# Two experts added on TensorE and six in DRAM, where it was one and seven

## The chip, the cores and the metric

The kernel runs on one core of a Trainium2 chip. The metric is the device time of one execution in microseconds. Times within the profile are counted from the start of the profiled span. An expert's number e runs from 0 to 7.

## What is computed

A vision tower of one block on 16 images of 96x96: patches are projected to 37 tokens of 256 features an image (592 tokens in all), a band attention with 16 heads follows, and then a mixture of eight experts in which each token goes to its two best experts, each with room for 93 tokens. Only the last part is touched:

```
h = h + attention(layernorm(h))
x = layernorm(h); gates = softmax(x @ router_w + router_b)
buf[e, slot] = x[token]                              # up to 93 tokens for each e
hid = gelu(buf @ w1[e] + b1[e])                      # 256 -> 1024
y[e] = hid @ w2[e] + b2[e]                           # 1024 -> 256
out = h + sum over e of gate[token, e] * y[e, slot of the token]
```

## The kernel before

Every engine has a program written out by hand, and semaphores order them. Tokens lie in five tiles (`TILES`): four of 128 rows and one of 80. `p_sb` holds, for each token tile and each expert, the one-hot of the token's slot (128 tokens x 8 x 93).

In the expert stage TensorE runs, for each e, `up(e)` (32 matmuls, L1180) and `down(e)` (24 matmuls, L1196: hidden and w2 are each split into a high and a low fp32r part). The order on TensorE is `up(0), transpose_p(0), up(1), slot_gate_rows, transpose_p(1), down(0), slot_gate_cols`, then `up(e+1), down(e)` for e from 1, and a last `combine`. ScalarE applies Gelu (L546), makes the high part of w2 (L507), multiplies the bias by the slot's gate (`gate_b2`, L534) and copies the transposed one-hots out of PSUM (`copy_pT`, L512). VectorE splits the hidden activations (L824, L826), makes half of the low part of w2 (L832) and the gated result `y_sb` (L851, two buffers, e even and odd). GpSimd makes the other half of the low part of w2 (`low_w2`, L385).

The results of experts come together in two ways. For the first `FAR` = 7 experts, GpSimd issues `add_y(e)` (L395): an indirect DMA that adds the 96 rows of `y_sb` into the DRAM tensor `sums`, which SyncE had filled with the residual h (L295). Each waits for `y_gated` of its expert and for the DMA of the one before (`y_added`); between them stand the `low_w2` of later experts in GpSimd's queue. For the last `NEAR` = 1 expert, VectorE splits y into `y_hi` and `y_lo` (L857, L859), and TensorE multiplies them by the transposed one-hot `pT_sb` into PSUM banks 0 to 2 (`combine`, L1207: five tiles x two parts = ten matmuls). `pT_sb` comes from `transpose_p` (L1077), in two rounds: tiles 0 to 3 through one PSUM bank after `up(0)`, tile 4 after `slot_gate_rows` (L1087), which finds gate and token number of each slot with ten matmuls of 372 columns. `slot_gate_cols` (L1095) turns these into columns, after ScalarE's copies (L553).

At the end SyncE waits for all DRAM adds (L303), reads `sums` back into `h_sb` in three parts (L305: 256, 256 and 80 tokens). VectorE adds PSUM to each part (L863) once the part is in and TensorE has signalled `y_final`, and SyncE writes it out (L309).

Of the kernel before, what the change touches and what calls it, by code (L numbers as in the profile page):

```python
# [9 lines left out]
TOKENS = IMAGES * SEQ  # L10
D = 256
# [4 lines left out]
PAIRS = HEADS * HD // 128  # L16
EXPERTS, HIDDEN = 8, 1024
HC = HIDDEN // 128
CAP = -(-TOKENS * 5 // (EXPERTS * 4))
SLOTS = EXPERTS * CAP  # L20
HALF_SLOTS = SLOTS // 2
EMB_ROWS = SEQ + 2
TILES = [(s, min(128, TOKENS - s)) for s in range(0, TOKENS, 128)]
NT = len(TILES)
# [9 lines left out]
C_ID, C_TRI, C_ONE, C_SLOT, C_EXP, C_ML, C_MR, C_EPS, C_TOK, C_SPARE, C_END = 0, 128, 256, 384, 480, 488, 600, 712, 720, 730, 736  # L34


NEAR = 1
FAR = EXPERTS - NEAR
ROWS = 96
PARTS = 2 * EXPERTS + 2  # L40


def build(nc, patches, wT, emb, emb_sel, consts, wq, wk, wv, bqk, bv, wo, bo, rw, rb, w1, b1, w2, b2, sums, out):
    f32, f32r, bf16, u32 = mybir.dt.float32, mybir.dt.float32r, mybir.dt.bfloat16, mybir.dt.uint32
    ALU, ACT, AX = mybir.AluOpType, mybir.ActivationFunctionType, mybir.AxisListType
    ctx = ExitStack()
    with ctx:
# [6 lines left out]
        at = [base]  # L54
# [7 lines left out]
        def sb(name, shape, dt, offset=None):  # L62
            n_bytes = 2 if dt == bf16 else 4
            for n in shape[1:]:
                n_bytes *= n
            return nc.alloc_sbuf_tensor_at(name, shape, dt, offset=region(n_bytes) if offset is None else offset)
# [7 lines left out]
        r_qk = region(4 * 2 * PAIRS * TOKENS)  # L74
# [15 lines left out]
        qT_sb = sb("qT_sb", [128, PAIRS, TOKENS], f32, r_qk)  # L90
        kT_sb = sb("kT_sb", [128, PAIRS, TOKENS], f32, r_qk + 4 * PAIRS * TOKENS)
        p_sb = sb("p_sb", [128, NT, EXPERTS, CAP], f32r, r_qk)
        pT_sb = sb("pT_sb", [CAP, TOKENS], f32r, r_qk + 4 * PAIRS * TOKENS)
        e_sb = sb("e_sb", [W3, 2, 2, 4, W3], f32, r_e)
        eT_sb = sb("eT_sb", [W3, 2, 2, 4, W3], f32, r_e + 4 * 16 * W3)
        x_hi = sb("x_hi", [128, NT, D], f32r, r_e)
# [4 lines left out]
        xe_sb = sb("xe_sb", [128, DC, EXPERTS, CAP], f32, r_ot)  # L101
        y_at = r_ot + 4 * DC * SLOTS
        y_sb = sb("y_sb", [ROWS, 2, D], f32, y_at)
        y_hi = sb("y_hi", [CAP, D], f32r, y_at + 4 * 2 * D)
        y_lo = sb("y_lo", [CAP, D], f32r, y_at + 4 * 4 * D)

        hidden_hi = sb("hidden_hi", [128, 2, HC, CAP], f32r, y_at + 4 * 6 * D)
        hidden_lo = sb("hidden_lo", [128, 2, HC, CAP], f32r, r_v + EXPERT_BYTES)
# [45 lines left out]
        gate_parts = sb("gate_parts", [128, NT, PARTS], f32r)  # L154
# [11 lines left out]
        bank = [ctx.enter_context(nc.psum_tensor(f"bank{i}", [128, 512], f32)) for i in range(8)]  # L166

        ident = const_sb[:, C_ID:C_ID + 128]
# [56 lines left out]
        LOGIT_COLS, COUNT_COLS = slice(0, EXPERTS), slice(EXPERTS, 2 * EXPERTS)  # L225
        XE_BANKS = [[0, 1], [2, 7]]
        P_BANK, GATE_BANKS = 6, [3, 2]
        P_ROUNDS = [(0, 1, 2, 3), (4,)]
        UP_BANKS, HIDDEN_BANKS, DOWN_BANKS = [4, 7], [0, 1], [5, 6]

        def lnT_bank(i):
# [82 lines left out]
        def _(pool):  # L314
# [73 lines left out]
            def add_y(e):  # L388
                pool.wait_ge(y_gated, e + 1)
                if e == 0:  # L390
                    pool.wait_ge(row_at_ready, 1)
                    pool.wait_ge(sums_set, 16 * NT)
                else:
                    pool.wait_ge(y_added, 16 * e)
                pool.indirect_dma_start(sums[:, :], bass.IndirectOffsetOnAxis(ap=row_at[:, e:e + 1], axis=0),  # L395
                                        y_sb[:, e % 2, :], None, compute_op=ALU.add).then_inc(y_added, 16)
# [4 lines left out]
            for e in range(2, EXPERTS):  # L401
                add_y(e - 2)
                low_w2(e)
            add_y(FAR - 1)

        @block.scalar
        def _(act):
# [98 lines left out]
                    cs = slice(k * HC // 2, (k + 1) * HC // 2)  # L506
                    act.activation(w2_hi[e % 2][:, cs, :], w2_sb[e][:, cs, :], ACT.Copy).then_inc(w2_hi_ready, 1)  # L507

            def copy_pT(r):
                s, n = TILES[P_ROUNDS[r][0]][0], sum(TILES[t][1] for t in P_ROUNDS[r])  # L510
                act.wait_ge(p_T, r + 1)
                act.activation(pT_sb[:, s:s + n], bank[P_BANK][0:CAP, 0:n], ACT.Copy).then_inc(pT_ready, 1)  # L512

            high_x(3)
            std_of(NT + 4)
# [21 lines left out]
            for e in range(EXPERTS):  # L537
                for q in range(2):
                    act.wait_ge(up_mm, 2 * e + q + 1)
                    if e >= 1:  # L540
                        act.wait_ge(hidden_ready, 2 * (e - 1) + q + 1)
                    else:
                        act.wait_ge(xe0_ready, q + 1)
                    for k in range(4):
                        c = 4 * q + k
                        act.activation(bank[HIDDEN_BANKS[q]][:, k * CAP:(k + 1) * CAP],  # L546
                                       bank[UP_BANKS[q]][:, k * CAP:(k + 1) * CAP], ACT.Gelu, bias=b1_sb[:, e, c:c + 1]).then_inc(gelu_ready, 1)
                if e < len(P_ROUNDS):
                    copy_pT(e)
                if e == 1:  # L550
                    for half in range(2):
                        act.wait_ge(gate_mm, half + 1)
                        act.activation(gate_rows[:, 4 * half:4 * half + 4, :],  # L553
                                       bank[GATE_BANKS[half]][0:PARTS, 0:HALF_SLOTS].rearrange("p (e c) -> p e c", e=4),
                                       ACT.Copy).then_inc(gate_rows_ready, 1)
                if e >= 2:
                    gate_b2(e - 1)
                if e + 1 < EXPERTS:
                    high_w2(e + 1)
                if e == 1:  # L560
                    gate_b2(0)
# [3 lines left out]
        def _(dve):  # L565
# [274 lines left out]
            for e in range(EXPERTS):  # L840
# [11 lines left out]
                                         b2_sb[:, e, :], ALU.mult, ALU.add).then_inc(y_gated, 1)  # L852
                if e + 2 < EXPERTS:
                    low_w2(e + 2)
            dve.wait_ge(y_gated, EXPERTS)
            last_y = y_sb[0:CAP, (EXPERTS - 1) % 2, :]
            dve.tensor_copy(y_hi[:, :], last_y).then_inc(y_hi_ready, 1)  # L857
            dve.wait_ge(y_hi_ready, 1)
            dve.tensor_tensor(y_lo[:, :], last_y, y_hi[:, :].bitcast(f32), ALU.subtract).then_inc(y_ready, 1)  # L859
            for i, (t, m, s, n) in enumerate(OUT_PARTS):  # L860
                dve.wait_ge(sums_in[i], 16)
                dve.wait_ge(y_final, i + 1)
# [5 lines left out]
        def _(pe):  # L868
# [199 lines left out]
                                      start=t == 0 and part is x_hi, stop=t == NT - 1 and part is x_lo)  # L1068
                    last.then_inc(dispatch_mm, 1)

            def transpose_p(r):
                if r:
                    pe.wait_ge(pT_ready, r)
                at = 0
                for t in P_ROUNDS[r]:
                    n = TILES[t][1]
                    last = pe.transpose(bank[P_BANK][0:CAP, at:at + n], p_sb[0:n, t, FAR, :].bitcast(f32), ident[0:n, 0:n])  # L1077
                    at += n
                last.then_inc(p_T, 1)

            def slot_gate_rows():
                pe.wait_ge(slot_ready, NT)
                pe.wait_ge(gate_lo_ready, 1)
                pe.wait_ge(token_no_ready, 1)
                for half in range(2):
                    for t, (s, n) in enumerate(TILES):
                        last = mm(bank[GATE_BANKS[half]][0:PARTS, 0:HALF_SLOTS], gate_parts[0:n, t, :],  # L1087
                                  p_sb[0:n, t, 4 * half:4 * half + 4, :].rearrange("p e c -> p (e c)"),
                                  start=t == 0, stop=t == NT - 1)
                    last.then_inc(gate_mm, 1)  # L1090

            def slot_gate_cols():
                pe.wait_ge(gate_rows_ready, 2)
                for e in range(EXPERTS):
                    last = pe.transpose(bank[GATE_BANKS[0]][0:CAP, e * PARTS:(e + 1) * PARTS], gate_rows[:, e, :],  # L1095
                                        ident[0:PARTS, 0:PARTS])
                last.then_inc(gate_T, 1)
# [85 lines left out]

            def down(e):
                if e == 1:
                    pe.wait_ge(pT_ready, len(P_ROUNDS))
                if e >= 2:
                    pe.wait_ge(y_gated, e - 1)
                for c in range(HC):
                    if c % (HC // 2) == 0:  # L1190
                        k = c // (HC // 2)
                        pe.wait_ge(hidden_ready, 2 * e + k + 1)
                        pe.wait_ge((w2_lo0_ready, w2_lo1_ready)[k], e + 1)
                    hi, lo = hidden_hi[:, e % 2, c, :], hidden_lo[:, e % 2, c, :]
                    for k, (x, w) in enumerate(((hi, w2_hi[e % 2]), (hi, w2_lo[e]), (lo, w2_hi[e % 2]))):
                        last = mm(bank[DOWN_BANKS[e % 2]][0:CAP, 0:D], x, w[:, c, :],  # L1196
                                  start=c == 0 and k == 0, stop=c == HC - 1 and k == 2)
                last.then_inc(down_mm, 1)

            def combine(e):  # L1200
                pe.wait_ge(y_ready, e - FAR + 1)
                if e == FAR:
                    pe.wait_ge(xe0_ready, 2)
                for t, (s, n) in enumerate(TILES):
                    for part in (y_hi, y_lo):

                        last = mm(bank[t // 2][0:n, (t % 2) * D:(t % 2 + 1) * D], pT_sb[:, s:s + n], part[:, :],  # L1207
                                  start=e == FAR and part is y_hi and t % 2 == 0,
                                  stop=e == EXPERTS - 1 and part is y_lo and (t % 2 == 1 or t == NT - 1),
                                  skip_group_check=True)  # L1210
                    if e == EXPERTS - 1 and (t % 2 == 1 or t == NT - 1):
                        last.then_inc(y_final, 1)

            up(0)
            transpose_p(0)
# [5 lines left out]
            for e in range(1, EXPERTS):  # L1221
                if e + 1 < EXPERTS:
                    up(e + 1)
                down(e)
            combine(EXPERTS - 1)


def constants():
# [61 lines left out]
```

## Time and profile before

| what | us |
|---|---|
| median of 3 runs (202.49 to 202.68) | 202.67 |
| the profiled execution's own time | 202.78 |
| span of the profiled execution | 201.0 |
| TensorE busy (matmul) | 186.9 |
| VectorE busy | 122.0 |
| ScalarE busy | 100.2 |
| GpSimd busy | 86.4 |
| granted TensorE clock, mean | 0.988 of full speed |

A matmul's end is modelled, and consecutive matmuls overlap, so the distance from start to start says what one costs on a busy TensorE. The chain of work that ended last tells which wait is the last one at each place; the timeline tells where an engine sat idle, and in brackets what released it.

### The profile page before, as it was taken

How to read it: one execution, taken by the hardware profiler on the slowest of the kernel's cores; microseconds unless marked ns; L12 is line 12 of the kernel's file. 1: busy time of each engine (PE TensorE's matmuls, PEld its weight loads, DVE VectorE, ACT ScalarE, POOL GpSimd, SP SyncE). 2: the span in 40 equal slices, each digit the busy share in tenths (PEclk: the TensorE clock that was granted, in tenths of full speed). 3: DMA queues.
4: the chain of work that ended last, by engine and by line, in shares of the span. 5: the costliest groups of instructions: out<-in, count | busy, mean ns of one | idle time of the engine just before them, and what ended most of it. 6: DMA issues, size and time to landing. Idle time of an engine off the chain costs nothing.

```text
span 201.0 us, 4224 instructions
## 1 busy us (share of the span) xinstructions
PE 186.9 (93%) x1587; PEld 164.2 (82%) x1587; DVE 122.0 (61%) x296; ACT 100.2 (50%) x353; POOL 86.4 (43%) x84
## 2 busy tenths in 40 slices
PE   7999899999998999989899999999999999999950
PEld 2676576689986988867688999999989999999940
DVE  0048699950036777787858768986467666655523
ACT  0160410036686566666886622833857665777300
POOL 1167367949404222345443122304134757495410
PEclk9999999999999999999999999999999999999995
DMA  5999991000000000094100019998009899220145
GB/s 191 367 387 345 333 375 35 0 0 3 0 2 3 0 3 2 0 330 140 70 39 3 0 27 382 302 384 284 2 3 315 261 322 382 42 36 3 16 97 168
DMA packets 16908, 28.41 MB, mean 141 GB/s; under 512 B 894, under 2 KB 12885, under 8 KB 16795
## 3 DMA queue, kind: packets, MB, share of 16 engines
q1 hardware_dynamic: 15408, 25.90, 37.5%
q0 software_dynamic: 1088, 1.32, 3.8%
q10 hardware_dynamic: 392, 0.92, 1.3%
q8 instruction: 13, 0.21, 0.5%
q14 instruction: 7, 0.06, 0.1%
HBM read 26.24 MB, written 1.90 MB: 140 GB/s over the span
## 4 chain that ended last, share of the span: by engine, by line
PE 61%; DVE 11%; ACT 10%; DMA 9%; issue 3%; SPq 2%; POOL 2%; DVEq 0%; POOLq 0%; ACTq 0%
PE bank L937 12%; PE bank L1180 12%; PE bank L1196 9%; ACT e_sb L454 7%; PE bank L1025 7%; DMA w_raw<-wv 6%; PE bank L1066 4%; PE bank L914 4%; PE bank L1006 3%; DVE w_hi L597 3%; PE bank L993 2%; DMA h_sb<-sums 2%; DMA sums<-y_sb,row_at 2%; DVE v_sb L619 1%; DVE neg_max L645 1%
## 5 line engine op out<-in xcount | busy, mean ns | idle before, releaser
L454 ACT ACTIVATE e_sb<-bank,neg_max 111x111 f32<-111x111 f32 (+1 forms) x96 | 31.7, 353 | 16.0 <-DVE neg_max L645 15.0
L353 POOL TENSOR_TENSOR e_sb<-e_sb,row_inv 111x444 f32<-111x444 f32 (+1 forms) x24 | 20.0, 843 | 39.1 <-DVE row_inv L664 39.1
L1180 PE MATMUL bank<-xe_sb,w 128*128 128x93 f32 x256 | 29.8, 275 | 0.0
L1180 PEld LDWEIGHTS bank<-xe_sb,w 128*128 128x128 f32 x256 | 29.2, 192 | 0.0
L385 POOL TENSOR_TENSOR w_lo<-w,w_hi 128x1024 fp32r<-128x1024 f32 x8 | 21.6, 2700 | 12.2 <-ACT w_hi L507 6.5
L937 PE MATMUL bank<-lnT_hi,w_hi 128*128 128x296 f32 x64 | 20.7, 324 | 1.2 <-DVE qT_sb L678 1.1
L507 ACT ACTIVATE w_hi<-w 128x1024 fp32r<-128x1024 f32 x16 | 16.0, 1050 | 9.4 <-PE bank L1196 9.4
L454 ACT ACTIVATION_READ_ACCUMULATOR e_sb<-bank,neg_max 111x1 f32 (+1 forms) x96 | 20.7, 216 | 0.0
L546 ACT ACTIVATE bank<-bank,b_sb 128x93 f32<-128x93 f32 x64 | 15.8, 313 | 6.8 <-PE bank L1180 6.8
L937 PE MATMUL bank<-lnT_hi,wqk_lo 128*128 128x296 f32 x64 | 19.2, 299 | 0.0
L395 POOL DMA_INDIRECT sums<-y_sb,row_at x7 | 11.2, 1595 | 18.5 <-DVE y_sb L851 11.0
L937 PE MATMUL bank<-lnT_lo,w_hi 128*128 128x296 f32 x64 | 19.0, 297 | 0.0
L1196 PE MATMUL bank<-w_hi,hidden_hi 128*93 128x256 f32 x64 | 18.4, 287 | 0.0
L1196 PE MATMUL bank<-w_lo,hidden_hi 128*93 128x256 f32 x64 | 18.0, 281 | 0.0
L1196 PE MATMUL bank<-w_hi,hidden_lo 128*93 128x256 f32 x64 | 18.0, 280 | 0.0
L335 POOL TENSOR_TENSOR wqk_lo<-w_raw,w_hi 128x512 fp32r<-128x512 f32 x8 | 12.3, 1564 | 6.3 <-DVE w_hi L597 6.3
L824 DVE CAST hidden_hi<-bank 128x372 fp32r<-128x372 f32 x16 | 8.7, 544 | 9.4 <-ACT bank L546 9.4
L880 PE MATMUL bank<-wT_sb,patches_sb 128*128 128x256 f32 (+1 forms) x60 | 14.3, 385 | 0.1
L937 PEld LDWEIGHTS bank<-lnT_hi,w_hi 128*128 128x128 f32 x64 | 12.0, 188 | 2.9 <-DVE qT_sb L678 1.5
L880 PEld LDWEIGHTS bank<-wT_sb,patches_sb 128*128 128x128 f32 (+1 forms) x60 | 10.5, 182 | 3.5 <-issue 0.8
L655 DVE COPY eT_sb<-bank 111x444 f32<-111x444 f32 (+1 forms) x24 | 12.6, 559 | 1.2 <-PE bank L993 1.2
L443 ACT ACTIVATE qT_sb<-bank,bqk_sb 128x296 f32<-128x296 f32 x9 | 4.6, 509 | 17.5 <-PE bank L937 17.5
(144 smaller groups left out, 451.0 us busy)
## 6 DMA issues: line engine op xcount, KB each, us to landing
w<-w SPq DMA_DIRECT2D x16, 1024.0 KB, 7.4
patches_sb<-patches SPq DMA_DIRECT2D x4, 384.0 KB, 7.5
w_raw<-wv SPq DMA_DIRECT2D x1, 1024.0 KB, 11.4
w_raw<-wq SPq DMA_DIRECT2D x1, 1024.0 KB, 14.9
w_raw<-wk SPq DMA_DIRECT2D x1, 1024.0 KB, 16.9
wo_sb<-wo SPq DMA_DIRECT2D x1, 1024.0 KB, 19.2
wT_sb<-wT ACTq DMA_DIRECT2D x2, 384.0 KB, 4.8
b_sb<-b SPq DMA_DIRECT2D x1, 744.0 KB
```

The source lines that it names most:

```text
L335: pool.tensor_tensor(lo, w_raw[:, i, c, cols], w_hi[:, i, c, cols].bitcast(f32), ALU.subtract)\
L353: pool.tensor_tensor(e, e, row_inv[0:n, g % 2, b, :].unsqueeze(2).to_broadcast([n, 4, n]), ALU.mult).then_inc(norm_ready, 1)
L385: pool.tensor_tensor(w2_lo[e][:, cs, :], w2_sb[e][:, cs, :], w2_hi[e % 2][:, cs, :].bitcast(f32), ALU.subtract).then_inc(w2_lo1_ready, 1)
L454: act.activation(e_sb[0:n, g % 2, b, j, 0:n], score_bank(g, b)[0:n, j * W3:j * W3 + n], ACT.Exp, bias=neg_max[0:n, g % 2, b, j:j + 1], acc ...
L507: act.activation(w2_hi[e % 2][:, cs, :], w2_sb[e][:, cs, :], ACT.Copy).then_inc(w2_hi_ready, 1)
L546: act.activation(bank[HIDDEN_BANKS[q]][:, k * CAP:(k + 1) * CAP], bank[UP_BANKS[q]][:, k * CAP:(k + 1) * CAP], ACT.Gelu, bias=b1_sb[:, e, ...
L655: dve.tensor_copy(eT_sb[0:n, g % 2, b, :, 0:n], bank[E_BANKS[b]][0:n, 0:4 * W3].rearrange("p (j n) -> p j n", j=4)[:, :, 0:n])\
L880: mm(dst, patches_sb[:, t, c, 0:n], wT_sb[:, c, :], start=c == 0, stop=False)
L937: last = mm(dst, w, x[:, c, tokens], start=c == 0 and k == 0, stop=c == DC - 1 and k == 2)
L1025: last = mm(bank[WO_BANKS[t]][0:n, 0:D], x, w[:, c, :], start=c == 0 and k == 0, stop=c == PAIRS - 1 and k == 2)
L1180: last = mm(bank[UP_BANKS[q]][:, k * CAP:(k + 1) * CAP], w1_sb[e][:, c, hc * 128:(hc + 1) * 128], xe_sb[:, c, e, :], start=c == 0, stop=c ...
L1196: last = mm(bank[DOWN_BANKS[e % 2]][0:CAP, 0:D], x, w[:, c, :], start=c == 0 and k == 0, stop=c == HC - 1 and k == 2)
```

## The change

`NEAR` becomes 2, so `FAR` becomes 6: the expert 6 no longer goes through DRAM but through the one-hot on TensorE, like expert 7. GpSimd's last indirect add goes; SyncE waits for six adds. `pT_sb`, `y_hi` and `y_lo` get an expert dimension. `transpose_p(i)` now makes tiles 0 to 3 of expert 6 + i (four 128x128 transposes in each of two rounds), and tile 4 of both is transposed inside `slot_gate_rows` into free columns of the two gate banks; ScalarE copies these after the gate rows. `slot_gate_cols` waits for the first of these two copies. VectorE splits y of expert 6 right after it is made. `combine` runs for both experts after `down(7)`, all five tiles of `y_hi` first, then those of `y_lo`, with a wait for each.

```
-NEAR = 1
+NEAR = 2
-            add_y(FAR - 1)                                          # GpSimd
...
+            def copy_pT(i):                                         # ScalarE
+                act.wait_ge(p_T, i + 1)
+                act.activation(pT_sb[:, i, 0:512], bank[P_BANK][0:CAP, :], ACT.Copy).then_inc(pT_ready, 1)
...
-                if e < len(P_ROUNDS):
+                if e < NEAR:
                     copy_pT(e)
...
+                    for half in range(2):
+                        act.activation(pT_sb[:, half, 512:TOKENS],
+                                       bank[GATE_BANKS[half]][0:CAP, TAIL_AT:TAIL_AT + TOKENS - 512],
+                                       ACT.Copy).then_inc(pT_ready, 1)
...
-            dve.wait_ge(y_gated, EXPERTS)                           # VectorE
-            last_y = y_sb[0:CAP, (EXPERTS - 1) % 2, :]
...
+                if e >= FAR:
+                    i = e - FAR
+                    dve.wait_ge(y_gated, e + 1)
+                    dve.tensor_copy(y_hi[:, i, :], y_sb[0:CAP, e % 2, :]).then_inc(y_hi_ready, 1)
+                    dve.wait_ge(y_hi_ready, i + 1)
+                    dve.tensor_tensor(y_lo[:, i, :], y_sb[0:CAP, e % 2, :], y_hi[:, i, :].bitcast(f32), ALU.subtract)\
+                       .then_inc(y_ready, 1)
...
+            def transpose_p(i):                                     # TensorE
+                if i:
+                    pe.wait_ge(pT_ready, i)
+                for t in range(NT - 1):
+                    last = pe.transpose(bank[P_BANK][0:CAP, t * 128:(t + 1) * 128], p_sb[:, t, FAR + i, :].bitcast(f32),
+                                        ident[:, :])
...
+                    pe.transpose(bank[GATE_BANKS[half]][0:CAP, TAIL_AT:TAIL_AT + n],
+                                 p_sb[0:n, NT - 1, FAR + half, :].bitcast(f32), ident[0:n, 0:n]).then_inc(gate_mm, 1)
...
             def slot_gate_cols():
                 pe.wait_ge(gate_rows_ready, 2)
+                pe.wait_ge(pT_ready, NEAR + 1)
...
+                i = e - FAR
+                if i == 0:
+                    pe.wait_ge(hidden_ready, 2 * EXPERTS)
+                    pe.wait_ge(pT_ready, 2 * NEAR)
+                for part, made in ((y_hi, y_hi_ready), (y_lo, y_ready)):
+                    pe.wait_ge(made, i + 1)
+                    final = i == NEAR - 1 and part is y_lo
+                    for t, (s, n) in enumerate(TILES):
+                        last = mm(bank[t // 2][0:n, (t % 2) * D:(t % 2 + 1) * D], pT_sb[:, i, s:s + n], part[:, i, :],
+                                  start=i == 0 and part is y_hi and t % 2 == 0,
+                                  stop=final and (t % 2 == 1 or t == NT - 1), skip_group_check=True)
+                        if final and (t % 2 == 1 or t == NT - 1):
+                            last.then_inc(y_final, 1)
...
-            combine(EXPERTS - 1)
+            for e in range(FAR, EXPERTS):
+                combine(e)
```

## Rows read from the trace of the kernel before

**Rows 1.** Chain that ended last, in order of time: start, us, what.

```profile
176.53 3.54 PE bank L1180 x32
180.07 2.86 PE bank L1196 x24
...
190.11 3.37 DMA sums<-y_sb,row_at
...
193.91 3.45 DMA h_sb<-sums
```

**Rows 2.** Busy time of engines by stretch: PE, PEld, DVE, ACT, POOL, PEclk, DMA, GB/s.

```profile
145.00:150.00 5.00, 5.00 (x40) 4.20 (x39) 3.22 (x5) 2.62 (x11) 2.36 (x1) 1.00 0.01 3
176.30:182.70 6.40, 6.40 (x58) 6.40 (x57) 3.88 (x6) 4.30 (x11) 4.84 (x3) 1.00 0.16 18
191.80:201.00 9.20, 1.79 (x13) 1.32 (x11) 2.89 (x6) 0.00 (x0) 0.00 (x0) 0.74 0.51 143
```

**Rows 3.** Timeline from the last down to the end: start, us, engine, what, [idle].

```profile
189.35 0.48 DVE L851 SCALAR_TENSOR_TENSOR y_sb<-bank,slot_gate,b_sb 93x256 f32<-93x256 f32 x1 [0.69 <-PE bank L1196]
191.87 0.28 PE L1196 MATMUL bank<-w_hi,hidden_lo 128*93 128x256 f32 x1
192.19 0.48 DVE L851 SCALAR_TENSOR_TENSOR y_sb<-bank,slot_gate,b_sb 93x256 f32<-93x256 f32 x1 [2.35 <-PE bank L1196]
192.70 0.29 DVE L857 CAST y_hi<-y_sb 93x256 fp32r<-93x256 f32 x1
193.03 0.42 DVE L859 TENSOR_TENSOR y_lo<-y_sb,y_hi 93x256 fp32r<-93x256 f32 x1
193.50 0.39 PE L1207 MATMUL bank<-y_hi,pT_sb 93*128 93x256 f32 x1 [1.35 <-DVE y_lo L859]
193.73 0.28 PE L1207 MATMUL bank<-y_lo,pT_sb 93*128 93x256 f32 x1
194.67 0.28 PE L1207 MATMUL bank<-y_lo,pT_sb 93*80 93x256 f32 x1
196.32 0.69 DVE L863 TENSOR_TENSOR h_sb<-h_sb,bank 128x512 f32<-128x512 f32 x1 [2.87 <-DMA h_sb<-sums]
197.39 0.69 DVE L863 TENSOR_TENSOR h_sb<-h_sb,bank 128x512 f32<-128x512 f32 x1 [0.38 <-DMA h_sb<-sums]
197.99 0.41 DVE L863 TENSOR_TENSOR h_sb<-h_sb,bank 80x256 f32<-80x256 f32 x1
198.53 0.46 SPq L309 DMA_DIRECT2D out<-h_sb  x1
```

**Rows 4.** GpSimd's timeline, the last two adds.

```profile
183.72 1.43 POOL L395 DMA_INDIRECT sums<-y_sb,row_at  x1 [2.35 <-DVE y_sb L851]
...
190.11 1.43 POOL L395 DMA_INDIRECT sums<-y_sb,row_at  x1 [2.55 <-DVE y_sb L851]
```

**Rows 5.** From issue to landing: the adds of L395; all transfers of `sums` (L395, L295, L305).

```profile
DMA to landing us min/median/max: 3.3/3.4/6.4
DMA to landing us min/median/max: 2.8/5.2/11.4
```

**Rows 6.** Timeline of ScalarE's copies, and of `slot_gate_cols` on TensorE.

```profile
142.40 0.60 ACT L512 ACTIVATE pT_sb<-bank 93x512 fp32r<-93x512 f32 x1
147.22 0.23 ACT L512 ACTIVATE pT_sb<-bank 93x80 fp32r<-93x80 f32 x1 [0.55 <-PE bank L1077]
147.35 0.82 ACT L553 ACTIVATE gate_rows<-bank 18x372 f32<-18x372 f32 x2
149.95 0.83 PE L1095 MATMUL bank<-const_sb,gate_rows 18*93 18x18 f32 x8
```

**Rows 7.** Transposes: two pieces of the chain; the group of four by shape.

```profile
141.46 0.44 PE bank L1077 x4
...
147.12 0.07 PE bank L1077
...
L1077 PE MATMUL bank<-const_sb,p_sb 128*93 128x128 f32 x4 | 0.6, 273 | 0.0
```

More of the change, by code:

```diff
@@ L92, in build @@
         p_sb = sb("p_sb", [128, NT, EXPERTS, CAP], f32r, r_qk)
-        pT_sb = sb("pT_sb", [CAP, TOKENS], f32r, r_qk + 4 * PAIRS * TOKENS)
+        pT_sb = sb("pT_sb", [CAP, NEAR, TOKENS], f32r, r_qk + 4 * PAIRS * TOKENS)
         e_sb = sb("e_sb", [W3, 2, 2, 4, W3], f32, r_e)
@@ L103, in build @@
         y_sb = sb("y_sb", [ROWS, 2, D], f32, y_at)
-        y_hi = sb("y_hi", [CAP, D], f32r, y_at + 4 * 2 * D)
-        y_lo = sb("y_lo", [CAP, D], f32r, y_at + 4 * 4 * D)
+        y_hi = sb("y_hi", [CAP, NEAR, D], f32r, y_at + 4 * 2 * D)
+        y_lo = sb("y_lo", [CAP, NEAR, D], f32r, y_at + 4 * (2 + NEAR) * D)
         hidden_hi = sb("hidden_hi", [128, 2, HC, CAP], f32r, y_at + 4 * 6 * D)
@@ L227, in build @@
         P_BANK, GATE_BANKS = 6, [3, 2]
-        P_ROUNDS = [(0, 1, 2, 3), (4,)]
+        TAIL_AT = HALF_SLOTS
         UP_BANKS, HIDDEN_BANKS, DOWN_BANKS = [4, 7], [0, 1], [5, 6]
@@ L507, in high_w2 @@
                     act.activation(w2_hi[e % 2][:, cs, :], w2_sb[e][:, cs, :], ACT.Copy).then_inc(w2_hi_ready, 1)
[L509 to L512, printed above, removed]
+            def copy_pT(i):
+                act.wait_ge(p_T, i + 1)
+                act.activation(pT_sb[:, i, 0:512], bank[P_BANK][0:CAP, :], ACT.Copy).then_inc(pT_ready, 1)
             high_x(3)
@@ L854, in _ @@
                     low_w2(e + 2)
-            dve.wait_ge(y_gated, EXPERTS)
-            last_y = y_sb[0:CAP, (EXPERTS - 1) % 2, :]
-            dve.tensor_copy(y_hi[:, :], last_y).then_inc(y_hi_ready, 1)
-            dve.wait_ge(y_hi_ready, 1)
-            dve.tensor_tensor(y_lo[:, :], last_y, y_hi[:, :].bitcast(f32), ALU.subtract).then_inc(y_ready, 1)
+                if e >= FAR:
[5 more added lines that the diff above has]
+                       .then_inc(y_ready, 1)
             for i, (t, m, s, n) in enumerate(OUT_PARTS):
@@ L1069, in dispatch @@
                     last.then_inc(dispatch_mm, 1)
[L1071 to L1078, printed above, removed]
+            def transpose_p(i):
[4 more added lines that the diff above has]
+                                        ident[:, :])
                 last.then_inc(p_T, 1)
@@ L1086, in slot_gate_rows @@
                     for t, (s, n) in enumerate(TILES):
[L1087 to L1090, printed above, removed]
+                        mm(bank[GATE_BANKS[half]][0:PARTS, 0:HALF_SLOTS], gate_parts[0:n, t, :],
+                           p_sb[0:n, t, 4 * half:4 * half + 4, :].rearrange("p e c -> p (e c)"),
+                           start=t == 0, stop=t == NT - 1)
+                    pe.transpose(bank[GATE_BANKS[half]][0:CAP, TAIL_AT:TAIL_AT + n],
+                                 p_sb[0:n, NT - 1, FAR + half, :].bitcast(f32), ident[0:n, 0:n]).then_inc(gate_mm, 1)
             def slot_gate_cols():
                 pe.wait_ge(gate_rows_ready, 2)
+                pe.wait_ge(pT_ready, NEAR + 1)
                 for e in range(EXPERTS):
@@ L1185, in down @@
                 if e == 1:
-                    pe.wait_ge(pT_ready, len(P_ROUNDS))
+                    pe.wait_ge(pT_ready, NEAR)
                 if e >= 2:
@@ L1200, in combine @@
             def combine(e):
[L1201 to L1212, printed above, removed]
+                i = e - FAR
[11 more added lines that the diff above has]
+                            last.then_inc(y_final, 1)
             up(0)
```

## The prediction

> **What bounds the kernel now.** I read the chain that ended last in order of time, to see which stretch is set by what; then the busy times by stretch; then the timeline of the last 12 us and that of the transposes.
>
> From 137 to 183 us the chain is nothing but TensorE: each expert has one piece of 32 and one of 24 matmuls, which end where the next begins, and together they take 6.40 us from `up` to `up` (176.53 to 182.93) [rows 1]. TensorE is busy for 6.40 of 6.40 us in such a stretch, at a granted clock of 1.00, which is the 2.4 GHz level [rows 2]. So what is added to TensorE's queue in this stage moves all that follows.
>
> In the last 9 us it is another matter: TensorE is busy for 1.79 of 9.20 us [rows 2]. Two paths start after the last two experts. On the first, y of expert 6 is made at 189.35, GpSimd issues its add at 190.11, the add has landed 3.37 us later, SyncE reads `sums` back and the chain gives that DMA 3.45 us [rows 1, 3, 4]. On the second, `down(7)` starts its last matmul at 191.87, y of expert 7 is made at 192.19, split by 193.45, and multiplied by the one-hot from 193.50 until 194.95 (194.67 and 0.28) [rows 3]. VectorE then sits idle for 2.87 us until 196.32, and its releaser is the read of `sums` [rows 3]. The DRAM path is the late one, and by about 1.4 us even against the very last matmul.
>
> **What goes.** The add of expert 6 [rows 4]. The last add is then that of expert 5, issued at 183.72. With the usual landing of 3.4 us [rows 5] SyncE may read at 187.1. The read took from 193.48 (when the last add had landed) to 197.39 (when the second large part was in), 3.9 us [rows 1, 3], so it ends near 191.0, while `down(7)` is still running. On SyncE nothing is queued between this wait and the writes of the output, so nothing is pushed back. GpSimd's queue ends with `low_w2(7)`, whose place doesn't change.
>
> **What is added in the middle, on TensorE.** There were four transposes of 128 and one of 80 rows; now there are eight and two. The chain gives 0.44 us to the four large ones, 0.11 us each, and 0.07 us to the one of 80 rows [rows 7]. For those inside `slot_gate_rows` I take 0.09, between the two, because they are of the small shape but stand among other matmuls. Sum: 0.44 + 2 x 0.09 - 0.07 = 0.55 us, and nothing covers it, since TensorE has no idle time there [rows 2]. Bounds: 0.43 us if the small ones cost 0.03 (below that a matmul would cost nothing), and 1.37 us if all five cost their whole recorded 273 ns [rows 7].
>
> ScalarE gets one copy of 0.60 in place of 0.23 us and two more of 0.23 [rows 6], 0.83 us in all. Its copies end at 148.17 now (147.35 + 0.82), 1.78 us before `slot_gate_cols` starts [rows 6], so this is free if the first tail ends before TensorE wants it there, which is the new wait. In the clock of before, the transposes end near 147.9, the copy at 148.5, the gate rows (0.82) at 149.3 and the first tail at 149.5; `slot_gate_cols` came at 149.95 and comes at 150.5 now [rows 6]. One microsecond is spare. Were it gone, `up(2)` to the end would wait as long as it is short. The other waits, those of `down(1)` and of `transpose_p(1)`, are on copies made microseconds before.
>
> VectorE splits y of expert 6 at about 189.9: 0.29 + 0.42 us, in front of an idle time of 2.35 us that it has before 192.19 [rows 3]. Free.
>
> **What is added at the end.** Ten more matmuls stand between `down(7)` and the last ten. In `combine` the starts lie 0.1175 us apart ((194.67 - 193.73) / 8) [rows 3]. All in times of before, without the 0.55:
>
> - `combine(6)` needs y of expert 6, ready at 190.6. It follows `down(7)` at 191.99, and lasts ten matmuls, until 193.16.
> - Meanwhile VectorE makes y of expert 7 and `y_hi` by 192.99, `y_lo` by 193.45 [rows 3], as before.
> - `combine(7)` starts its `y_hi` at 193.16 (ready since 192.99) and its `y_lo` at 193.75 (ready since 193.45). So `combine(6)` fills the 1.35 us in which TensorE waited [rows 3], and what was one wait for `y_lo` is no wait.
> - The second matmul of `y_lo` completes bank 0: it starts at 193.86 and ends 0.28 later, at 194.14. VectorE's first add starts 0.04 later, as it does behind `down(7)` (191.87 + 0.28 = 192.15, then 192.19) [rows 3]: 194.18.
> - The three adds no longer wait for parts of `sums`. The third add started 0.60 us after the second, which lasts 0.69 [rows 3]; I take the same step. So the adds start at 194.18, 194.78 and 195.38 and end at 194.87, 195.47 and 195.79.
> - The last write started 0.13 us after the end of the third add (197.99 + 0.41, then 198.53) [rows 3]: 195.92. From the start of the last write to the end of the span it was 201.0 - 198.53 = 2.47 us. New end: 198.39.
>
> With the 0.55 us of the middle: 198.94, against 201.0. The gain is 2.06 us, of 2.61 at the end less 0.55 before. The profiled execution took 202.78 us, 0.11 more than the median of the runs; 202.78 - 2.06 = 200.72, and from the median 200.61. I take 200.7.
>
> **A rule on transposes.** The trace has the four transposes 0.11 us apart, with a recorded duration of 273 ns each [rows 7], and a granted clock of 1.00 in the stretch that holds the fifth [rows 2]. The Trainium skill, page "TensorE: Matmul & The Clock Gate", section "Part 4: PE-mode transpose", puts a transpose at about 275 ns in a kernel's context and says that transposes don't count as activity that raises the clock. By the first half five more would cost 1.38 us instead of my 0.55, and the time would be near 201.5; the trace agrees with 275 as a duration, not as a step from start to start. What the second half would do here is the last rival below.
>
> **The rivals.**
>
> *The transposes cost their whole duration.* Each waits for the one before: 5 x 0.273 = 1.37 us [rows 7] instead of 0.55, so 200.7 + 0.8 = 201.5. Against it stands 0.11 from start to start, though of transposes that follow each other into one bank; for it, that the small ones now stand between groups of other matmuls. 0.08.
>
> *The end is shorter than my steps.* If the first write's landing or the adds overlap more, or TensorE regains some of the 0.55 at its waits, the time is 199.9 to 200.2. Nothing in the rows shows where. 0.05.
>
> *The last add lands late, and the kernel is slower.* Two things wait for expert 5's add: the read of `sums`, and VectorE's y of expert 7, which takes the same buffer. The second of VectorE's adds needs `sums` 3.9 us after the landing. It was at 197.39 before; the add is issued at 183.72 + 0.55, so from a landing time of 9.2 us on (197.39 - 3.9 - 184.27) all is lost. The adds landed within 3.3 to 6.4 us; a transfer to `sums` took up to 11.4 [rows 5]. With 11.4 the read ends at 199.6, 2.2 us later than before, and the time is near 205. For it: all adds go one behind the other. Against it: the long ones came beside loads of weights, and from 176 us on the DMA share is 0.16 [rows 2]; even 6.4 us hides, with some 0.8 us to spare. 0.03.
>
> *The clock falls behind the transposes, and the kernel is slower.* Four large transposes then stand directly ahead of `down(0)`. If the granted clock went to its lower level, 1.2 GHz, for `down(0)` and `slot_gate_cols`, some 3.6 us of TensorE's work would take twice as long, and the time would be near 204.3; it decides from 2.06 us of such work on. Against it: 1.00 from 145 to 150 [rows 2], with matmuls of 372 columns ahead and of 256 behind; it was lower only in the last stretch (0.74), in which TensorE had gone idle [rows 2]. 0.02.
>
> *The copies or an unseen stall eat the gain,* as ScalarE would if it came 1.5 us later than I reckon: 202.3 to 203. 0.03, half of it the same, half slower.
>
> **How the numbers follow.** The forecast, 200.2 to 201.2, has 0.79; the rivals have 0.08, 0.05, 0.03, 0.02 and 0.03. The likeliest is 200.7. To hold 8 in 10, the range takes in the whole cost of the transposes at the top, and a little of the shorter end: 200.1 to 201.6. A measurement of this kernel can tell 0.2%, 0.4 us, from no change. Faster by more: 0.79 + 0.08 + 0.05, less a little for what I haven't seen, 0.91. Within: 0.03. Slower: 0.06.
>
> **What the profile after would show.** Six indirect adds, and the read of `sums` issued near 187.7 and landed before `down(7)` ends. The piece of 24 matmuls that stands at 180.07 [rows 1] moves to about 180.6, by the price of the transposes. No idle time of TensorE between `down(7)` and the last matmul, twenty matmuls 0.12 us apart. The first output add near 194.7, released by TensorE and no longer by the DMA. `slot_gate_cols` shows no wait for ScalarE. The forecast is wrong if the idle time ahead of the output adds is still put down to the DMA, if that piece moved by over 1 us, or if VectorE waits long between its three adds.

## The result: 201.25 us, and the profile after

The changed kernel takes 201.25 us (median of 4, 200.75 to 201.34), where the kernel before took 202.62. The ratio is 0.9928, with an interval from 0.9911 to 0.9945: faster by 0.7%. The forecast was 200.7 with a range from 200.1 to 201.6. So the direction and the range held, but the gain is 1.4 us and not 2.0. The profiled execution alone looks better than that: 200.75 us, and a span of 198.9 where the forecast's sum came to 198.94. Why the first trace confirms nearly every step while the median lies 0.5 us above it is the main question below.

The chain that ended last, of the changed kernel (start, us, what; the pieces answer to [rows 1]):

```profile
176.92 3.54 PE bank L1185 x32
180.46 2.85 PE bank L1201 x24
183.31 3.54 PE bank L1185 x32
186.85 5.68 PE bank L1201 x48
192.54 2.36 PE bank L1214 x20
194.95 0.09 issue
195.03 0.89 DVEq L47
195.92 0.32 DVE h_sb L868
```

The chain no longer leaves TensorE at 183: it stays there until the last matmul of the two combines, and no DMA of `sums` stands in it. Twenty matmuls take 2.36 us, 0.118 each.

The timeline of the same stretch, some lines of SyncE, TensorE and VectorE (start, us, engine, what, idle time before it and its releaser), answers to [rows 3]:

```profile
187.45 1.39 SPq L305 DMA_DIRECT2D h_sb<-sums  x3
...
192.37 0.74 PE L1214 MATMUL bank<-y_hi,pT_sb 93*128 93x256 f32 x5
...
193.41 0.42 DVE L863 TENSOR_TENSOR y_lo<-y_sb,y_hi 93x256 fp32r<-93x256 f32 x1
193.54 0.75 PE L1214 MATMUL bank<-y_hi,pT_sb 93*128 93x256 f32 x5
194.13 0.76 PE L1214 MATMUL bank<-y_lo,pT_sb 93*128 93x256 f32 x5
194.64 1.61 DVE L868 TENSOR_TENSOR h_sb<-h_sb,bank 128x512 f32<-128x512 f32 x3 [0.80 <-PE bank L1214]
195.35 1.51 SPq L309 DMA_DIRECT2D out<-h_sb  x3
```

`sums` is read 6 us earlier than before, and the first output add starts at 194.64, released by TensorE. The three adds follow each other without a gap (1.61 us in all), as the sum had them. Busy times by stretch (PE, PEld, DVE, ACT, POOL, PEclk, DMA, GB/s) answer to [rows 2]:

```profile
145.00:150.40 5.40, 5.40 (x44) 4.66 (x43) 3.22 (x5) 3.07 (x12) 2.22 (x1) 1.00 0.01 3
176.70:183.10 6.40, 6.40 (x58) 6.40 (x57) 3.88 (x6) 4.30 (x11) 4.67 (x3) 1.00 0.18 22
192.20:198.90 6.70, 2.69 (x23) 2.44 (x21) 2.80 (x6) 0.00 (x0) 0.00 (x0) 0.94 0.28 91
```

The granted clock stays at 1.00 in the stretch that holds the transposes (145.00 to 150.40), so the rival of the falling clock had nothing to stand on from the first trace on.

### The profile page after: what moved, and what is told of

The parts are those of the page before. It is cut to its first block, busy times and chain, and to the rows that moved or that the text cites. A ratio compares the mean times of both kernels' runs of the same rounds, so it can differ in the third digit from the quotient of the medians.

```text
span 198.9 us, 4257 instructions
## 1 busy us (share of the span) xinstructions
PE 189.0 (95%) x1602; PEld 166.7 (84%) x1602; DVE 122.5 (62%) x298; ACT 100.5 (51%) x355; POOL 84.9 (43%) x83
## 4 chain that ended last, share of the span: by engine, by line
PE 67%; DVE 11%; ACT 10%; DMA 6%; issue 2%; SPq 2%; DVEq 0%; ACTq 0%
PE bank L1185 14%; PE bank L942 13%; PE bank L1201 11%; ACT e_sb L453 7%; PE bank L1030 7%; DMA w_raw<-wv 6%; PE bank L1071 4%; PE bank L919 4%; PE bank L1011 3%; DVE w_hi L600 3%; PE bank L998 2%; DVE v_sb L622 2%; DVE neg_max L648 1%; PE bank L986 1%; PE bank L1053 1%
## 5 line engine op out<-in xcount | busy, mean ns | idle before, releaser
L395 POOL DMA_INDIRECT sums<-y_sb,row_at x6 | 9.6, 1607 | 16.6 <-DMA sums<-y_sb,row_at 9.2
L885 PE MATMUL bank<-wT_sb,patches_sb 128*128 128x256 f32 (+1 forms) x60 | 14.9, 401 | 0.0
L885 PEld LDWEIGHTS bank<-wT_sb,patches_sb 128*128 128x128 f32 (+1 forms) x60 | 11.2, 194 | 3.4 <-DMA patches_sb<-patches 0.9
```

The source lines that it names most:

```text
L885: mm(dst, patches_sb[:, t, c, 0:n], wT_sb[:, c, :], start=c == 0, stop=False)
```

## Experiments

### The middle alone

The transposes for both experts, their copies and the new wait, with the end of before:

```
-            for e in range(FAR, EXPERTS):
-                combine(e)
+            combine()                 # expert 7 alone, as before
...
+            add_y(FAR)                # GpSimd: the seventh add
```

> The middle of the change alone: the transposes for both experts, their copies and the wait in slot_gate_cols, but seven DRAM adds and one combine as before. Theory: 0.11 us for each large transpose and 0.09 for the small ones, so 0.55 us slower than the kernel before, 203.2, and the same again on the piece of down matmuls of expert 5. Rival (each transpose costs its recorded 273 ns): 1.4 us slower, 204.0. Rival (the clock falls): over 2 us slower with a granted clock under 1.00 behind the transposes.

Measured: 203.11 us against 202.57 (ratio 1.0022, 1.0011 to 1.0033), so 0.54 us slower. The chain of this run shows the price by itself:

```profile
138.00 3.60 PE bank L1186 x32
141.60 0.44 PE bank L1081 x4
142.04 3.54 PE bank L1186 x32
145.58 0.85 PE bank L1091 x5
146.43 0.07 PE bank L1094
146.50 0.83 PE bank L1091 x5
147.32 0.07 PE bank L1094
147.40 0.45 PE bank L1081 x4
147.84 2.84 PE bank L1202 x24
```

From the first `up` to the first `down` it is 9.84 us. In the kernel before it was 9.32 (137.86 to 147.18). Large transposes cost 0.11 each, small ones 0.07, also between groups of other matmuls. The rival with 273 ns each is out, and so is the falling clock: in this trace the granted clock is 1.00 in every stretch from 138 to 160 us.

### The end alone

Six adds in DRAM and two combines, with the five transposes of before. The one-hot of expert 7 stands in for that of expert 6.

```
-                    last = pe.transpose(bank[P_BANK][0:CAP, at:at + n], p_sb[0:n, t, FAR, :].bitcast(f32), ident[0:n, 0:n])
+                    last = pe.transpose(bank[P_BANK][0:CAP, at:at + n], p_sb[0:n, t, EXPERTS - 1, :].bitcast(f32), ident[0:n, 0:n])
...
+                        last = mm(bank[t // 2][0:n, (t % 2) * D:(t % 2 + 1) * D], pT_sb[:, s:s + n], part[:, i, :],
```

> The end of the change alone: six DRAM adds and the combine of both experts, but the transposes of before, for expert 7 only. The one-hot of expert 7 is used for expert 6 too, so expert 6 goes to the wrong tokens; the work is the same. Theory: the end gains 2.6 us, 200.0. Rival (part of the gain is lost at the end itself, in the ten more matmuls or in the adds): 200.5 or more.

Measured: 200.56 against 202.57, so 2.0 us faster (ratio 0.9888, 0.9874 to 0.9903). That is the rival's number: 0.6 us of the forecast end gain are missing here, in a kernel without the new transposes. The middle is therefore not where they went, and 2.0 less 0.54 is 1.5, near what the change gains. It is not the rival's cause, though: the new end is about as long as the forecast's steps made it (182.57 us from the landing of the first weights in the section on more traces, against 198.39 - 15.94 = 182.45), so at most 0.1 us was lost in the ten matmuls or in the adds.

### The removal alone

The kernel before, with expert 6 left out of the sum: its DRAM add is not made, and nothing takes its place.

```
-            sp.wait_ge(y_added, 16 * FAR)
+            sp.wait_ge(y_added, 16 * (FAR - 1))
...
-            add_y(FAR - 1)
```

> The kernel before without the DRAM add of expert 6 (expert 6 is left out of the sum; nothing takes its place). This is the removal alone. Theory: the end is then set by TensorE's combine of expert 7 and gains 2.6 us at the trace's own DRAM times, 2.2 at those of the middle-only run, whose read of sums took 0.3 us less; so 200.0 to 200.4. Rival (part of the gain was never there, since something besides the DRAM path also ended late): 201 or more, with the first output add later than 1.1 us behind the split of expert 7.

Measured: 200.92 against 202.61, 1.7 us faster. The time lies 0.5 us above the upper end of what was expected, nearly at the rival's 201; part of that is an early delay, to which the section on more traces comes (its trace has the first weights in at 16.38 us, the first trace of before at 15.94). In the trace the end is TensorE's, as expected:

```profile
193.49 0.42 DVE L858 TENSOR_TENSOR y_lo<-y_sb,y_hi 93x256 fp32r<-93x256 f32 x1
193.97 0.39 PE L1206 MATMUL bank<-y_hi,pT_sb 93*128 93x256 f32 x1 [1.35 <-DVE y_lo L858]
...
194.82 1.28 DVE L862 TENSOR_TENSOR h_sb<-h_sb,bank 128x512 f32<-128x512 f32 x2 [0.90 <-PE bank L1206]
```

The first add comes 0.91 us behind the end of the split, released by TensorE, and not later than 1.1 as the rival had it. From the first weights to the end of the span it is 182.7 us, where the traces of before have 184.6 to 185.1. The removal frees what the DRAM path cost, and the question is only how much that is. The end alone, with ten more matmuls, is not longer but 0.15 us shorter behind the first weights (182.57): there the combine of expert 7 starts on `y_hi` before `y_lo` is made, while here it waits for `y_lo`. That the order of the combine gives these 0.15 us is read from single traces and was not tried by itself.

### The ten matmuls of expert 6

The changed kernel without `combine(6)`; expert 6 is left out of the sum.

```
-            for e in range(FAR, EXPERTS):
-                combine(e)
+            combine(EXPERTS - 1)
```

> The changed kernel without the ten matmuls that add expert 6 on TensorE (expert 6 is left out of the sum; its transposes and the split of its result stay). Theory: they fill the time in which TensorE would wait for the result of expert 7, so leaving them out gains 0.1 us at most, and TensorE shows an idle time of about 1.0 us between down(7) and the combine. Rival (they are on the path): 1.2 us faster than the changed kernel. In the trace, counted from the landing of the first weights (w_raw from wv) to the end of the span: 183.0 us by the theory, 181.9 by the rival.

Measured: 201.46, against 201.00 of the changed kernel on the same chip; it is not faster. That it is slower isn't shown: the intervals of the two ratios to before overlap (0.9925 to 0.9965, and 0.9901 to 0.9948). Behind the landing of the first weights there are 183.2 us, against 183.0 to 183.1 with the ten matmuls. In their place TensorE waits:

```profile
193.77 0.83 PE L1214 MATMUL bank<-y_hi,pT_sb 93*128 93x256 f32 x5 [0.99 <-DVE y_hi L861]
```

So `combine(6)` is free, as the forecast said: it fills a wait of 0.99 us.

### More traces of both kernels

No edit: the kernel before and the changed one, run again for further traces. The expectation of `e10_after` is that of `e11_after` too.

> The changed kernel once more, for a second trace and more times. The theory of the prediction (the middle costs 0.5 us, the end gains 2.6) gives a gain of about 2.0 us in every execution, so 200.6 and a span near 198.9. The median of the first runs was 201.25, and the profiled one among them 200.75: a rival says that 0.5 us come and go somewhere ahead of the expert stage and have nothing to do with the change. Then the trace shows the distance from the first up matmul to the end unchanged, at about 61.2 us, whatever the whole span is. If the 0.5 us belong to the change, that distance varies with the span.

> The kernel before once more, for a second trace. From the landing of the first weights to the end of the span its first trace had 185.06 us, and the middle-only run 185.26, of which 0.55 are the transposes: so a second trace of the kernel before should have 184.7 if its first one had a slow read of sums, 185.06 if that read is usual. With 184.7 the end's gain is 2.2 and not 2.6.

> The changed kernel once more, for a third trace. Two of its traces have 183.08 and 183.04 us from the landing of the first weights to the end of the span, and these two executions took 200.8, while most take 201.3. If the 0.5 us come from the landing of the first weights, a trace of an execution at 201.3 has that landing near 16.4 us and again 183.05 behind it. If they come from behind it, the landing is near 15.9 and the rest longer.

> The changed kernel, a look for a trace of an execution near 201.3 us. If the landing of the first weights makes the difference, it is near 16.4 us there and 183.05 us follow; if not, more than 183.3 follow and the trace shows where.

> The kernel before, a third trace. If the slow read of sums in its first trace was the exception, 184.7 us follow the landing of the first weights, as in its second trace; if it is usual, 185.05.

Measured, from each trace: the start of VectorE's first work on the first attention weights (`w_raw` from `wv`), which that DMA releases, and what follows until the end of the span.

| trace | time | span | first weights in at | from there to the end |
|---|---|---|---|---|
| before, first | 202.78 | 201.0 | 15.94 | 185.06 |
| before, second | 202.48 | 200.7 | 16.00 | 184.70 |
| before, third | 202.72 | 200.9 | 16.34 | 184.56 |
| changed, first | 200.75 | 198.9 | 15.82 | 183.08 |
| changed, second | 200.85 | 199.0 | 15.96 | 183.04 |
| changed, third | 200.86 | 199.1 | 15.99 | 183.11 |
| changed, fourth | 200.99 | 199.2 | 16.09 | 183.11 |
| changed, fifth | 201.34 | 199.5 | 16.41 | 183.09 |
| middle alone | 203.15 | 201.3 | 16.04 | 185.26 |
| end alone | 200.68 | 198.9 | 16.33 | 182.57 |

The medians of these sets of times are 201.29 and 201.00 for the changed kernel, beside 202.57 and 202.61 for the one before: 1.3 and 1.6 us faster.

The changed kernel's part behind the first weights is the same in five executions to 0.07 us, though spans are given to 0.1 us only; up to the first output add, whose start is given to 0.01, it is 178.78 to 178.82. All that makes 200.75 of one traced execution and 201.34 of another is the landing of these weights, 16 us into the span, in code that the change doesn't touch. Of the 0.59 us between the two, 0.47 are a longer transfer and 0.11 a later issue. Two lines of the chain show it; first the changed kernel's first trace, then its fifth, then the first trace of the kernel before:

```profile
4.55 11.25 DMA w_raw<-wv
15.82 3.58 DVE w_hi L600 x4
```

```profile
4.66 11.72 DMA w_raw<-wv
16.41 3.58 DVE w_hi L600 x4
```

```profile
4.50 11.42 DMA w_raw<-wv
15.94 3.57 DVE w_hi L597 x4
```

The kernel before is different: its part varies too, by 0.50 us, and the first trace, on which the forecast was built, has the longest of the three. The output adds of the second and the third trace, to be held against [rows 3]; the second:

```profile
189.43 0.48 DVE L851 SCALAR_TENSOR_TENSOR y_sb<-bank,slot_gate,b_sb 93x256 f32<-93x256 f32 x1 [0.69 <-PE bank L1196]
...
196.04 0.69 DVE L863 TENSOR_TENSOR h_sb<-h_sb,bank 128x512 f32<-128x512 f32 x1 [2.52 <-DMA h_sb<-sums]
197.08 1.01 DVE L863 TENSOR_TENSOR h_sb<-h_sb,bank 128x512 f32<-128x512 f32 x2 [0.35 <-DMA h_sb<-sums]
```

and the third:

```profile
189.74 0.48 DVE L851 SCALAR_TENSOR_TENSOR y_sb<-bank,slot_gate,b_sb 93x256 f32<-93x256 f32 x1 [0.70 <-PE bank L1196]
...
196.56 1.68 DVE L863 TENSOR_TENSOR h_sb<-h_sb,bank 128x512 f32<-128x512 f32 x3 [2.72 <-DMA h_sb<-sums]
```

From y of expert 6 to the end of the third add: 9.05 us in the first trace (189.35 to 198.40), 8.66 in the second (to 198.09), 8.50 in the third (to 198.24). In the third, the second add didn't wait for its part of `sums` at all. Up to y of expert 6 the three traces agree: it starts 173.40 to 173.43 us behind the first weights. The last DRAM add takes nearly the same time in all of them (3.37, 3.33 and 3.32 us in the chain). What differs is the read of `sums`, to which the chain gives 3.45 us in the first trace [rows 1], 3.11 in the second and 2.96 in the third:

```profile
193.94 3.11 DMA h_sb<-sums
```

```profile
194.25 2.96 DMA h_sb<-sums
```

The path that replaced it has no transfer until the output, and there the same spread of the read costs nothing: in the fourth trace of the changed kernel it landed within 2.6 to 3.5 us, in the first within 2.6 to 2.9, and both have 183.1 us behind the first weights.

### A faster version: the transposes in place of dummy matmuls

TensorE runs some matmuls whose result nobody reads (`keep_clock`), to stay busy while it waits for slots and tokens. Both rounds of large transposes can stand there, if the second goes through another bank:

```
             dispatch(3)
-            keep_clock(5, 8)
+            transpose_p(0)            # into bank 5
             dispatch(4)
-            keep_clock(5, 12)
+            transpose_p(1)            # into bank 6
...
-                if e == 1:
-                    pe.wait_ge(pT_ready, NEAR)
+                if e < NEAR:
+                    pe.wait_ge(pT_ready, e + 1)
```

> The eight large transposes stand in the place of dummy matmuls that only keep TensorE busy while it waits: four instead of 8 dummies after dispatch(3), four instead of 12 after dispatch(4), into two banks. Theory: TensorE waits there anyway, so the 0.88 us that these eight cost between up(0) and down(0) are free, and the kernel gains 0.9 us over the change: 0.9 us less from the first up matmul to the end. Rival (transposes don't hold the clock as the dummies do): the granted clock falls below 1.00 around up(0), and up to 1.8 us are lost.

Measured: 200.77, against 201.29 of the changed kernel on the same chip. The span has 181.98 us behind the first weights (198.0, 16.02), 1.1 less than the changed kernel, more than the 0.9 expected. The 12 dummies ahead of `up(0)` were themselves longer than the four transposes in their place, which take 0.44 us; the chain of the changed kernel has

```profile
137.04 0.69 PE bank L1053 x12
```

The rival is out: the granted clock is 1.00 in every stretch from 131 to 146 us. But of the 1.1 us only 0.5 reach the time: in all four executions 2.5 us lie outside the span. In the other kernels it is 1.76 to 1.95, but for one execution of the kernel without the ten matmuls (2.33). What these 0.7 us are, no trace shows; that stays open.

So one round alone was moved, the one ahead of `up(0)`:

```
             dispatch(4)
-            keep_clock(5, 12)
+            transpose_p(0)
...
             up(0)
-            transpose_p(0)
             up(1)
```

> Of the two rounds of large transposes only the one for expert 6 is moved, to the place of the 12 dummy matmuls ahead of up(0); the other stays behind slot_gate_rows. Theory: 0.44 us leave the stage behind up(0), and 4 transposes of 0.11 us take the place of 12 dummies that took 0.69, so from the landing of the first weights to the end of the span 183.06 - 0.44 - 0.25 = 182.4 us; with the usual 1.8 us outside the span, 0.7 us faster than the changed kernel. Rival: the time outside the span becomes 2.5 us, as where both rounds were moved, and nothing is gained on the clock on the wall.

Measured: 200.61 (ratio to before 0.9888, 0.9867 to 0.991), with 1.80 to 1.95 us outside the span. The trace has 182.45 us behind the first weights (span 198.9, first weights at 16.45), against 182.4 expected. (In this trace the early part of the chain runs over TensorE's first matmuls and not over these weights; the wait for them is there all the same.) Its chain, and the busy times around it:

```profile
136.29 1.41 PE bank L1071 x8
137.71 0.44 PE bank L1080 x4
138.15 7.12 PE bank L1185 x64
```

```profile
133.00:142.00 9.00, 9.00 (x81) 8.71 (x79) 6.79 (x20) 3.95 (x11) 2.36 (x1) 1.00 0.86 299
```

The transposes go straight over into `up`, and the granted clock is 1.00 without these 12 dummies; the eight ahead of `dispatch(4)` still run. All four of its executions (200.15 to 200.78) are faster than the two of the changed kernel on this chip (200.99 and 201.34) and than all seven of the kernel before.

## Why the prediction was right in kind and short in size

**What bounds the kernel: right.** The DRAM path set the end. Without the add of expert 6 the first output add is released by TensorE, and the kernel is 1.7 us faster (the removal alone).

**The price of the middle: right.** 0.55 us was the sum. From the first `up` to the first `down` it is 9.84 instead of 9.32 us, 0.52 more, and the middle alone is 0.54 us slower. The small transposes cost 0.07 and not 0.09. From there on nothing is lost or regained: from the first `down` to the `up` of expert 6 it is 29.35 us in both traces (147.18 to 176.53, 147.57 to 176.92). The rule of the Trainium skill, page "TensorE: Matmul & The Clock Gate", section "Part 4: PE-mode transpose", was weighed rightly: its about 275 ns agrees with the recorded duration (274 here), and 0.11 us is what one costs in a row. Its second half, that transposes don't count as activity, cost nothing here, at a granted clock of 1.00; more than four in a row were not tried.

**ScalarE's copies: free, as said.** The two tails are copied by 149.16; `slot_gate_cols` starts at 150.35:

```profile
148.11 0.81 ACT L552 ACTIVATE gate_rows<-bank 18x372 f32<-18x372 f32 x2
148.82 0.34 ACT L556 ACTIVATE pT_sb<-bank 93x80 fp32r<-93x80 f32 x2
```

The tails cost 0.34 together, less than twice the 0.23 of one [rows 6].

**The steps at the end: right, one by one.** The first output add was forecast at 194.73 (194.18 and 0.55) and stands at 194.64, in a trace whose first weights came 0.12 earlier. The three adds take 1.61 us, as forecast. `combine(6)` fills the wait; without it nothing is gained.

**The term that failed: the gain of 2.61 us at the end.** It was made as the difference of two lengths. The new one was reckoned step by step and is right: 183.08 us behind the first weights, against 198.94 - 15.94 = 183.00. The old one was read from one execution, as 201.0 less the steps, and that execution had the longest DRAM tail of the three traced: 9.05 us where two others have 8.66 and 8.50. With those, the gain behind the first weights is 1.6 and 1.5 us in place of 2.0 (184.70 or 184.56 less 183.1); with the mean of all three it is 1.7. What the usual tail is, three traces don't settle. The end alone measured 2.0 us instead of 2.6, and with the middle's 0.54 this gives 1.5; the change measured 1.4. The prediction set the whole span of one profiled execution against steps that contained no DMA wait, and noted only that this execution took 0.11 us more than the median.

**What the time missed by: the landing of the first weights.** The long tail bears on the gain, but not on the time: in the forecast time of 200.72 the tail cancels, since 198.39 is made of steps that start from TensorE's own times. What it does hold is the landing in that trace, 15.94. With 16.41, as in the fifth trace of the changed kernel, the same steps give 201.2, and that execution took 201.34. The trace of before that the forecast was built on had an early landing and a long tail, and its 202.78 showed neither. The traced executions of the changed kernel are not typical of it: in each of its three larger sets of times the traced one is the fastest, and the median of all 15 times is 201.23. If the rest of an untraced execution is as fixed as in the five traces, the landing was near 16.3 in most; no trace of them shows it. Whether it lands later on the whole than in the kernel before, with 15.94 to 16.34 in three traces, these are too few to say. Such a difference, or a still shorter DRAM tail in the executions of before that have no trace, would explain what lies between the 1.5 to 1.6 us of these traces and the 1.3 to 1.6 of the medians; that is open.

**Luck.** The measured 201.25 lies just above the forecast's own 200.2 to 201.2, to which 0.79 was given. It is within the range because the top was stretched for transposes at their whole duration, and that did not happen. And the first trace met the span of 198.94 in part because its weights landed 0.12 us earlier than in the trace that the sum was built on.

**The rivals.** The whole duration of a transpose, the falling clock and the late copies are out by the runs and traces above. A late landing of the last add did not occur: the read of `sums` is issued at 187.45 and landed 2.6 to 2.9 us later, 1.2 us or more before `down(7)` ends. That the end might be shorter than the steps was the wrong direction: the end is as long as the steps, and what was shorter is the tail of the kernel before. The landing of the first weights was among no rival's conditions.

## What to carry to other kernels

A gain that consists in taking a DMA off the end can be the difference between a fixed length and one that varies, as here: price the old path by several executions or by the shorter end of its transfers, and expect that the one profile at hand may show its long end. If a kernel's time comes in steps that no change explains, follow the chain from the span's start and look for the first wait on a load: two traces that agree to 0.07 us from there on have their difference ahead of it. And matmuls that only keep an engine busy are a place for work that has to be done anyway.

## What the runs showed of the hardware

The landing of the first weights, a transfer of 1 MB queued behind the patches, takes between 11.25 and 11.72 us in five executions of the changed kernel, and the 183.1 us behind it keep their length to 0.07 us. The read of `sums`, 592 rows of 1 KB in three transfers, landed within 2.5 to 3.5 us of its issues, with a slowest part of 2.9 us in the first trace of the changed kernel and 3.5 in its fourth. Four fp32 transposes of 128x93 cost 0.44 us in a row at a granted clock of 1.00, and one of 80x93 between groups of 372-column matmuls 0.07, with recorded durations of 274 and 230 ns.
